# The B rows of the last two batches of a state-space scan: broadcast by DMA instead of by selection matmuls

## The edit

B rows are stored to DRAM beside the C rows. In the first 32 steps nothing changes for B. In the last 32 a load brings the B rows and the C rows of two states, by two DMAs, and VectorE reads the B row from SBUF; the selection matmuls of those steps are gone. Loads bring two states instead of four in all steps, so there are 32 of them, and the fills are issued behind every second one.

```diff
-CH = 4
+CH = 2
...
-        c_dram = nc.dram_tensor("state_rows", [NST, T], F32, kind="Internal").ap()
+        bc_dram = nc.dram_tensor("state_rows", [2 * NST, T], F32, kind="Internal").ap()
...
-        rows_c = [v2(sc(CH * L), CH) for _ in range(2)]
+        rows = [sc(2 * CH * L).rearrange("p (w j t) -> p w j t", w=2, j=CH) for _ in range(2)]
...
-        c_row = lambda s: rows_c[s // CH % 2][:, s % CH].unsqueeze(1).to_broadcast([P, ND, L])
-        b_bank = lambda s: (bank(3 + s % 2) if s < LATE else bank(6))[:, 0:L]
+        row_of = lambda s, w: rows[s // CH % 2][:, w, s % CH].unsqueeze(1).to_broadcast([P, ND, L])
+        b_bank = lambda s: bank(3 + s % 2)[:, 0:L]
...
+        def rows_count(s):
+
+            turn, late = s // CH // 2 + 1, LATE // CH // 2
+            return 16 * (turn + max(0, turn - late))
...
-                sp.dma_start(c_dram[:, lo:hi], xdbl[RANK + NST:NPROJ, lo:hi]).then_inc(rows_st, 16)
+                sp.dma_start(bc_dram[:, lo:hi], xdbl[RANK:NPROJ, lo:hi]).then_inc(rows_st, 16)
...
-                src = c_dram[n:n + CH, b * L:(b + 1) * L]
-                sp.dma_start(rows_c[c % 2], src.partition_broadcast(P)).then_inc(rows_ld[c % 2], 16)
+                for w in range(2):
+                    if w or c * CH >= LATE:
+                        src = bc_dram[w * NST + n:w * NST + n + CH, b * L:(b + 1) * L]
+                        sp.dma_start(rows[c % 2][:, w], src.partition_broadcast(P)).then_inc(rows_ld[c % 2], 16)
...
+            load_rows(2)
             store_rows(1)
+            load_rows(3)
             stack_parts(1)
-            load_rows(2)
             sp.wait_ge(consts, 19)
-            for c in range(3, NS // CH):
+            for c in range(4, NS // CH):
                 load_rows(c)
-                if c == 3:
+                if c == 6:
...
-                if 3 <= c < 11:
-                    fill_records(c - 3)
-                if c >= 8:
-                    fill_rows(c - 8)
+                if c % 2 and 7 <= c < 23:
+                    fill_records((c - 7) // 2)
+                if c % 2 and c >= 17:
+                    fill_rows((c - 17) // 2)
...
-                if s < LATE:
-                    wait(pe, dbu_done, s - 1)
-                elif s == LATE:
-                    pe.wait_ge(scan_done, s)
-                else:
-                    pe.wait_ge(dbu_done, s)
+                wait(pe, dbu_done, s - 1)
...
                 if k + 2 < LATE:
                     state_rows(k + 2)
-                elif LATE <= k + 1 < NS:
-                    state_rows(k + 1)
...
-                dve.wait_ge(b_rdy, s + 1)
+                if s < LATE:
+                    dve.wait_ge(b_rdy, s + 1)
+                    b_row = b_bank(s).unsqueeze(1).to_broadcast([P, ND, L])
+                else:
+                    if s % CH == 0:
+                        dve.wait_ge(rows_ld[s // CH % 2], rows_count(s))
+                    b_row = row_of(s, 0)
...
                 dve.tensor_tensor(v2(du_place(s), ND), dtu[:, :, b * L:(b + 1) * L],
-                                  b_bank(s).unsqueeze(1).to_broadcast([P, ND, L]), ALU.mult).then_inc(dbu_done, 1)
+                                  b_row, ALU.mult).then_inc(dbu_done, 1)
```

More of the change, by code:

```diff
@@ L586, in states @@
                 if s % CH == 0:
-                    pool.wait_ge(rows_ld[s // CH % 2], 16 * (s // CH // 2 + 1))
+                    pool.wait_ge(rows_ld[s // CH % 2], rows_count(s))
                 n = s % NST
@@ L594, in states @@
                 place = yacc if first else prod[s % 2]
-                pool.tensor_tensor(place, hst[s % 2], c_row(s), ALU.mult).then_inc(prod_done, 1)
+                pool.tensor_tensor(place, hst[s % 2], row_of(s, 1), ALU.mult).then_inc(prod_done, 1)
                 if s >= PAIRED and n:
```

## The program it belongs to

```python
x_dbl = jnp.einsum('bdl,ed->bel', x, x_proj_w)
dt_low, Bm, Cm = jnp.split(x_dbl, [dt_rank, dt_rank + d_state], axis=1)
...
def step(state, inp):
    d, b, c, u = inp
    dA = jnp.exp(d[..., None] * A)
    state = state * dA + (d * u)[..., None] * b[:, None, :]
    y = jnp.einsum('bdn,bn->bd', state, c)
    return (state, y)
...
x = x + jnp.tanh(g_xattn[0]) * _L0_xattn_ref(ctx_1024, ...)
x = x + jnp.tanh(g_ffn[0]) * _L0_ffn_ref(_layernorm(x, axis=-1), L0_ffn_c_fc, L0_ffn_c_proj)
x = x + jnp.tanh(g_xattn[1]) * _L1_xattn_ref(_layernorm(x, axis=-1), ctx_1024, mask_BxS2_bf1, ...)
x = x + jnp.tanh(g_ffn[1]) * _L1_ffn_ref(_layernorm(x, axis=-1), ...)
```

## The kernel as it stood

| what | before |
|---|---|
| time, median of 3 | 641.28 us (640.16 to 641.58) |
| profiled execution | 638.09 us, span 636.4 us |
| PE (TensorE matmul) busy | 524.8 us (82%) |
| DVE (VectorE) busy | 449.8 us (71%) |
| ACT (ScalarE) busy | 364.0 us (57%) |
| POOL (GpSimd) busy | 284.6 us (45%) |
| loads of `state_rows` | 16 of 512 KB, 5.4 us from issue to landing |
| fills of 1,092 KB and of 1,024 KB | 8 each, 9.0 and 7.5 us to landing |
| scan of steps 0 to 31 (`du` in PSUM) | 24.4 to 143.1 us |
| scan of steps 32 to 63 (`du` in SBUF) | 144.2 to 295.3 us |

### One profiled run, no edit

The page is one execution under the profiler, slowest core; times in us unless marked ns, Lnnn a source line. Parts: engine busy times, 40 slices in busy tenths (PEclk is TensorE's granted clock), DMA queues, the critical chain, the costliest instruction groups (busy, mean ns, idle before and its releaser), DMA issues. The chain is left out here.

```text
span 636.4 us, 10808 instructions
## 1 busy us (share of the span) xinstructions
PE 524.8 (82%) x2660; PEld 402.1 (63%) x2660; DVE 449.8 (71%) x1390; ACT 364.0 (57%) x991; POOL 284.6 (45%) x289
## 2 busy tenths in 40 slices
PE   6965788778899999999989999998821999999600
PEld 4521354445678887778878789987611888888400
DVE  4838987776969789787676585575540688888658
ACT  3969775644879778695656856654410445455200
POOL 1514644435675456664047137017424355655500
PEclk9976598988899999999999999998965999999955
DMA  7313666654532023300982039202195358987395
GB/s 252 92 53 74 196 186 197 172 169 169 171 100 100 19 83 100 99 2 17 308 234 81 2 91 363 86 18 100 70 277 187 95 163 266 289 284 219 107 382 212
DMA packets 88602, 96.74 MB, mean 152 GB/s; under 512 B 7234, under 2 KB 80602, under 8 KB 87530
## 3 DMA queue, kind: packets, MB, share of 16 engines
q1 hardware_dynamic: 77498, 75.66, 39.3%
q0 software_dynamic: 6144, 17.34, 7.4%
q10 hardware_dynamic: 4912, 3.17, 1.8%
HBM read 60.20 MB, written 35.78 MB: 151 GB/s over the span
## 5 line engine op out<-in xcount | busy, mean ns | idle before, releaser
L955 PE MATMUL ps<-big 128*128 128x256 f32 (+6 forms) x1864 | 435.5, 374 | 35.6 <-DVE ps L1453 13.3
L955 PEld LDWEIGHTS ps<-big 128*128 128x128 f32 (+2 forms) x1864 | 301.0, 183 | 124.6 <-DVE ps L1453 30.8
L595 POOL TENSOR_TENSOR big<-big 128x512 f32<-128x512 f32 x64 | 87.1, 1362 | 126.8 <-DVE big L1462 101.9
L630 POOL DMA_INDIRECT dispatched<-big x64 | 62.5, 976 | 82.7 <-DVE big L1658 48.5
L659 POOL DMA_INDIRECT expert_out<-big x64 | 61.4, 959 | 55.7 <-issue 42.4
L845 ACT ACTIVATE big<-big 128x256 f32<-128x256 f32 x128 | 57.9, 502 | 43.9 <-DVE big L1581 43.5
L1570 DVE CUSTOM_DVE_ANT_0 big<-ps,big 128x256 f32<-128x256 f32 x128 | 48.9, 418 | 36.0 <-PE ps L955 33.2
L834 ACT ACTIVATE big<-big 128x256 f32<-128x256 f32 x128 | 63.4, 499 | 2.6 <-DVE big L1570 2.0
L752 ACT ACTIVATE big<-big 128x255 f32<-128x255 f32 x128 | 56.9, 498 | 2.0 <-issue 1.0
L935 ACT ACTIVATE big<-ps 128x256 f32<-128x256 f32 x64 | 24.5, 383 | 40.8 <-PE ps L1315 40.6
L955 PE MATMUL ps<-big,ident 128*128 128x512 f32 x68 | 47.0, 781 | 0.4
(11 more groups left out here) (198 smaller groups left out, 645.0 us busy)
## 6 DMA issues: line engine op xcount, KB each, us to landing
dispatched<-initrec SPq DMA_DIRECT2D x8, 1092.0 KB, 9.0
big<-dispatched SPq DMA_DIRECT2D x32, 273.0 KB
big<-state_rows SPq DMA_DIRECT2D x16, 512.0 KB, 5.4
expert_out<-zeros SPq DMA_DIRECT2D x8, 1024.0 KB, 7.5
big<-in_L_ffn_w_gate SPq DMA_DIRECT2D x32, 256.0 KB, 5.3
big<-in_L_ffn_w_up SPq DMA_DIRECT2D x32, 256.0 KB, 5.6
big<-in_L_ffn_w_down SPq DMA_DIRECT2D x32, 256.0 KB, 5.4
big<-expert_out SPq DMA_DIRECT2D x3, 2048.0 KB, 13.8
```

The lines of the kernel that those rows point to most:

```text
L595: pool.tensor_tensor(place, hst[s % 2], c_row(s), ALU.mult).then_inc(prod_done, 1)
L630: pool.indirect_dma_start(xg_dram, bass.IndirectOffsetOnAxis(loc[:, (2 * b + h) % 4, i:i + 1], 0), rec[:, (2 * b + h) % 4, :], None).then_ ...
L955: mm = lambda o, a, b, s, e, **k: pe.matmul(o, a, b, start=s, stop=e, **k)
```

## On the chip

New time over old: 1.0027, so close to no change.

The kernel after takes 641.86 us (median of 22 runs, 638.97 to 643.24), the kernel before 640.09 us in 22 runs taken beside it. The ratio is 1.0027, with a 95% interval of 1.0017 to 1.0037: slower by about 1.7 us. (The 641.28 us told at first was the median of three of these runs.)

A forecast was written before the change was run, and what follows sets the result against it. From state 32 on, TensorE and VectorE were both taken as near their limit, either able to set a step of about 4 to 5 us. Terms -5 + 7 + 1 = +3 us gave 644 us, range 635 to 652.

The forecast's parts named there:

- the relief of TensorE: Late steps: removing the selection matmuls, 8.7 us with 2.7 us of waits, gives about 5 us net in a busy stream.
- The exclusion as I read it from the trace before: Late steps: SBUF-only operations of VectorE and GpSimd exclude each other, so the new input product shuts out GpSimd's product, about 0.6 us.
- Its size, 7 us: Late steps: the next scan waits 0.6 us longer in 16 of 32 steps, 10 us of VectorE time, 7 us exposed.
- 16 short steps: Late stage: if 16 of 32 steps are short, each next scan waits 0.6 us longer, 10 us of VectorE time.
- The loads: Row loads released three states ahead instead of five, about 8 us against 5.4 us to landing: 1 us of stalls.
- The strongest way to the other side: TensorE alone sets the pace, VectorE's stretch fits its slack, nearly 8.7 us returns: 633 to 636 us; faster by over 0.2%: 0.33.

## Review

### Why the prediction had the right cost and the wrong relief

**The main cause of the outcome.** The late input product lost its PSUM operand. With both operands in SBUF it and GpSimd's operations shut each other out: GpSimd's product went from a mean of 1.28 to 1.66 us and VectorE's input product from 0.67 to 0.87 us. Giving the product a PSUM operand again, with the loads kept and the matmuls still away, took the time from 641.86 to 635.43 us. So this cost 6.0 us (by the ratios, 1.0027 to 0.9933) and the rest of the change gave 4.4 us (639.85 to 635.43); the sum is the measured loss of about 1.7 us. The Trainium skill, in "SBUF — State Buffer", section "Who interferes with whom", says that a VectorE instruction with two SBUF inputs contends with a GpSimd instruction that reads SBUF, and that one with at most one SBUF input, outside VectorE's two-port modes, does not. The two forms of this product agree: beside GpSimd's product, which starts 0.1 us behind it, GpSimd takes 1.70 us with the product's form `big<-big` and 1.28 us with `big<-big,ps`.

The split into 6.0 and 4.4 us holds in this order of steps only. With the matmuls kept in both kernels, the SBUF operand with its loads of B rows cost 2.4 us of the time (642.20 against 639.79 us). In the scans the two prices are near each other: from the scan of state 33 to that of state 63, 5.5 us without the matmuls (149.72 against 144.20) and 4.1 us with them (149.17 against 145.07). The rest of the difference lies behind the last scan, where these kernels do the same work. There the kernel before and the one with only the new order of loads take 342.3 and 342.4 us to the end, and the four others 340.4 to 340.7 us, with a little more granted clock (0.99 and 0.81 before in the 150 and 80 us behind the scan of state 63; 0.99 and 0.83 after; 1.00 and 0.81 with only the entry changed). Why these kernels get more clock there, and whether they get it in every execution, stays open.

**The step that failed: the relief of TensorE, 5 us spread over the steps of a busy stream.** Its size came out near, at 4.4 us, and that was luck, for the mechanism was another. The 31 matmuls and 2.7 us of waits that I priced are those from 143.5 us on. The first of the 32 matmuls stands at 143.22 us, just outside, behind a wait of 4.00 us for the scan of state 31, and that wait I did not count. With nothing but the B rows of states 32 and 33 made earlier, in other PSUM banks, the kernel before took 636.49 us, 3.4 us less, with every matmul kept. Without the matmuls and with a PSUM operand it took 635.43 us, only 1.1 us less again, and the intervals of the two (0.9932 to 0.9967 and 0.9915 to 0.9950) overlap. From the scan of state 33 to that of state 63, the busy stream that I meant, the kernel without matmuls (144.20 us) is 0.9 us ahead of the kernel before and 0.3 us ahead of the one with only the entry changed. With the matmuls put back beside the SBUF operand it took 642.20 us against 641.86. So 8.7 us of recorded matmul time were worth about 1 us. Of the 4.4 us the traces put 1.9 us up to the scan of state 33, 0.9 us in the stream and 1.9 us behind the last scan, where the clock was higher (the profile's first scan starts 1.1 us later, which goes the other way). TensorE is recorded busy for 22.00 of 22 us there, which I took as a limit near at hand; in 225 to 247 us of the profile after, without these matmuls, it is still 21.88 us. The recorded share did not tell what a matmul was worth.

**The exclusion as I read it from the trace before: right.** I took the scan of 1.94 us, started inside GpSimd's addition, for the sign of it, and said that the new product would shut GpSimd's out. The trace after shows it in 29 of 33 products.

**Its size, 7 us: too high by 1 us.** I counted 16 short steps at 0.6 us, 10 us of VectorE time, and 7 us exposed. VectorE's product and scan together rose by 8.9 us (21.3 to 27.9 and 44.5 to 46.8), and 6.0 us of the time are due to the operand. Step by step, from the scan of state 33 to that of state 63, the kernel after has 16 of 30 steps longer than with the PSUM operand, by 7.7 us together or 0.48 us each, and 4 steps shorter, by 2.2 us together. My count of 16 had no source, and that it fits is luck. The delay was smaller: GpSimd's product was stretched by 0.42 us, and I had 0.6. And the place was partly another: I had the next scan wait longer in each short step. The trace shows besides that the later addition starts together with the scan or behind it in 6 of 30 steps (2.27 us for the addition, 1.22 us for the scan), and the input product behind it pays 1.65 us in place of 0.67. In the kernel before the scan paid 0.7 us at such a place already, so only the difference is new.

**The loads: 1 us counted, nothing measured.** The new order of loads alone took 639.79 us, ratio 1.0001 (0.9989 to 1.0014). In the trace after, one wait of 1.1 us for a load is all, and the loads land in 4.0 us in place of 5.4.

**The sum.** The forecast of 644 us was -5 + 7 + 1 = +3 us on a median of three runs, 641.28 us. The same kernel has 640.09 us over 22 runs, so 1.2 us of the 2.1 us by which the forecast lies above 641.86 us are in the starting point. The rest is in the terms: measured, they were -4.4 + 6.0 + 0 = +1.6 us. The direction, slower, and the range of 635 to 652 us held. The strongest way to the other side was 633 to 636 us, with TensorE alone setting the pace. It did not come: with the operand in PSUM the time does lie there, at 635.43 us, but most of that gain is the entry's and the clock's and not the matmuls'.

### What to carry to other kernels

Before a small operand is moved from PSUM to SBUF to save a cheap matmul, look which engine works beside its reader: if VectorE's instruction then has only SBUF inputs and GpSimd runs at the same time, take the price of a stretched scan or product from the trace, and weigh it against what the matmul costs on the path, not against its busy time. Before removing work from an engine that is recorded as full, look for single long waits in its queue (here 4.0 us at the change of stage), and let the window of the rows begin before the stage does, for such a wait lies at its edge. Mending that one wait took 3.4 us off the time; taking away all the matmuls took about 1 us more. And subtract starts within a stage: the whole span of a single profile carried 2.5 us of wandering start, and 1.7 us behind the last scan, where nothing had been changed and the granted clock differed.

### What the runs showed of the hardware that was not expected

The stretch of the one that comes second is not the whole rest of the first: the input product runs from 221.29 for 0.67 us, GpSimd's starts at 221.40, and takes 1.70 us, 0.42 us over its 1.28, where 0.56 us of the first were left. The Trainium skill, in the same section of "SBUF — State Buffer", says in its point on VectorE's two-port modes that whoever issues first has the shared pair for the whole instruction and the other fully blocks. For this product, with its two SBUF inputs, the trace agrees on who pays, and shows 0.42 us where the recorded durations would give 0.56.

A load of 512 KB of rows as two of 256 KB landed in 4.0 us (median of 48) against 5.4 us (median of 16), and twice the row traffic in the late stage (DMA share 0.41 of 145 to 300 us, against 0.27 before) stretched none of these operations: with the product reading PSUM, GpSimd's product and addition (1.28 and 1.31 us) and the input product (0.66 us) stood at their means of before.
